# Two more embedding tables looked up on TensorE, and a new order of the work around them

## What was changed

- Tables 2 and 7 (1250 rows each, 10 chunks each) move from the gathered ones to the looked-up ones: 9 tables and 78 chunks a unit where there were 7 and 58; 17 tables are gathered, 272 gathers in all. A tile still has five bankfuls of transposes, the last of two tables.
- A sample's slot in E shrinks from 32 to 27 columns, without pads. The dots of a tile go in two halves, each in its own bank, with one lookup of the next unit between the halves.
- All nine lookups of a unit run during the unit before. The first layer of the MLP of the last unit follows the dots of tile 0, as before; its input is split a little earlier.
- The products of a unit are stored by one transfer (before four) and loaded by 13 (before four). The two tiles of the last unit have each their own store and loads.
- The gathers read their indices from the whole array of ids, without a copy for each unit.
- In the last unit the dense matmuls of the first layer run ahead of the wait for the pairs, and 20 transposes that nobody reads stand between the MLPs of the two last tiles.
- The ids of the lookups are loaded in groups of three tables, and the tables are staged in eight places, three in flight.

```diff
-ONE_HOT = [1, 10, 13, 14, 15, 22, 0]
...
+ONE_HOT = [1, 10, 13, 14, 15, 22, 0, 2, 7]
...
-SLOT = 32
...
+HALVES = 2
...
-ONE_HOT_RING = 12
...
+ONE_HOT_RING = 11
 ACC_BANKS = 4
+STAGES_IN_E = 5
+TABLES_IN_FLIGHT = 3
+WARMING = 20
...
+def prologue_steps():
+    turns = [(j, g) for j in range(TILES_PER_UNIT) for g in range(BANKFULS)]
+    for k in range(ONE_HOT_TABLES):
+        yield "look up", 0, k
+        for j, g in turns[k : k + 1] if k < ONE_HOT_TABLES - 1 else turns[k:]:
+            yield "turn", 0, j, g
+def first_unit_steps(j):
+    lookups = range(0, 4) if j == 0 else range(4, ONE_HOT_TABLES)
+    yield "dots", 0, j, 0
+    yield "look up", 1, lookups[0]
+    yield "dots", 0, j, 1
+    for k in lookups[1:]:
+        yield "look up", 1, k
+def tile_steps(u, j):
+    if u == 0:
+        yield from first_unit_steps(j)
+    elif u == LAST:
+        yield from last_unit_steps(j)
+    elif j == 0:
+        yield "look up", u + 1, 0
+        yield "turn", u, j, 0
+        yield "look up", u + 1, 1
+        yield "turn", u, j, 1
+        yield "turn", u, j, 2
+        yield "look up", u + 1, 2
+        for g in range(3, BANKFULS):
+            yield "turn", u, j, g
+        yield "dots", u, j, 0
+        yield "look up", u + 1, BETWEEN[j]
+        yield "dots", u, j, 1
+        for i in range(H1_CHUNKS):
+            yield "hidden", u - 1, i
+    else:
+        yield "look up", u + 1, 4
+        yield "turn", u, j, 0
+        for i in range(H1_CHUNKS, HIDDEN):
+            yield "hidden", u - 1, i
+        yield "look up", u + 1, 5
+        yield "turn", u, j, 1
+        yield "look up", u + 1, 6
+        yield "scores", u - 1
+        yield "turn", u, j, 2
+        for k in range(7, ONE_HOT_TABLES - 1):
+            yield "look up", u + 1, k
+        for g in range(3, BANKFULS):
+            yield "turn", u, j, g
+        yield "dots", u, j, 0
+        yield "look up", u + 1, BETWEEN[j]
+        yield "dots", u, j, 1
...
+    products = nc.dram_tensor("products_scratch", [P, VECTORS * UNIT_GROUPS], F32).ap()
+    products_last = [
+        nc.dram_tensor(f"products_last{j}", [P, VECTORS * GROUPS], F32).ap() for j in range(TILES_PER_UNIT)
+    ]
...
+    def diagonals(scratch, g):
+        quadrants = scratch.rearrange("(s n) (m g) -> (n m) s g", s=SAMPLES_PER_GROUP, g=g)
+        return quadrants[0 : PAIR_J * ROW_STEP].rearrange("(j k) s g -> j k s g", k=ROW_STEP)
...
+                            pool.wait_ge(ids_landed, 16)
+                            pool.wait_ge(turned_done[j][g], u)
+                        for n in gathers(g):
+                            f = GATHERED[n - 1]
+                            col = (u * TILES_PER_UNIT + j) * FEATURES + f
+                            pool.indirect_dma_start(
+                                out=rows[:, j, n, :], out_offset=None, in_=tables[f],
+                                in_offset=bass.IndirectOffsetOnAxis(ap=ids_all[:, col : col + 1], axis=0),
+                            ).then_inc(rows_landed[j][g], 16)
...
+            def move_unit(u):
+                for b in range(HALVES):
+                    sp.wait_ge(dots_read[b], (u + 1) * TILES_PER_UNIT)
+                if u >= 1:
+                    sp.wait_ge(pairs_landed, u * LOADS)
+                sp.dma_start(products, prods[:].rearrange("p m g -> p (m g)")).then_inc(prods_stored, 16)
+                if u + 2 < UNITS:
+                    load_ids((u + 2) * ID_GROUPS + 1)
+                sp.wait_ge(prods_stored, (u + 1) * 16)
+                if u == 0:
+                    sp.wait_ge(w1_ready, W1_READY)
+                else:
+                    sp.wait_ge(acc_read, ACC_USE["hidden", u - 1, H1_CHUNKS - 1] + 1)
+                for part in range(PAIR_PARTS):
+                    load_pairs(sp, part, products, UNIT_GROUPS, 0, pairs_landed)
...
-                for s in range(SAMPLES_PER_GROUP):
-                    sp.dma_start(
-                        products_store[:, :, s, :], prods[s * SLOT : s * SLOT + VECTORS, :, :]
-                    ).then_inc(prods_stored, 16)
-                free_count = ahead(sp, 0 if is_unit(u, 0) else mlp_use(u - 1) + H1_CHUNKS)
-                sp.wait_ge(prods_stored, (u + 1) * MOVES)
-                wait(sp, acc_read, free_count)
-                for part in range(PAIR_CHUNKS + 1):
-                    load_pairs(sp, part, slice(0, UNIT), pairs_landed)
...
-                for batch in range(BATCHES):
-                    b = batch % 2
-                    wait(pe, dots_read[b], u * READS + (j * BATCHES + batch) // 2)
-                    for x in range(BATCH_GROUPS):
-                        for s in range(SAMPLES_PER_GROUP):
-                            at = (batch * BATCH_GROUPS + x) * P + s * SLOT
-                            last = nc.tensor.matmul(
-                                dots[b][s * SLOT : (s + 1) * SLOT, x, :VECTORS],
-                                E[:, q, j, at : at + SLOT], E[:, q, j, at : at + VECTORS],
-                                start=True, stop=True,
-                            )
...
+                for x in range(HALF_GROUPS):
+                    for s in range(SAMPLES_PER_GROUP):
+                        at = ((half * HALF_GROUPS + x) * SAMPLES_PER_GROUP + s) * VECTORS
+                        vectors = E[:, q, j, at : at + VECTORS]
+                        last = nc.tensor.matmul(
+                            dots[half][s * QUADRANT : s * QUADRANT + VECTORS, x, :VECTORS], vectors, vectors,
+                            start=True, stop=True,
+                        )
+                last.then_inc(dots_done[half], 1)
...
+            def last_first_layer(j):
+                cols = slice(j * P, (j + 1) * P)
+                for i in range(H1_CHUNKS):
+                    step = ("last hidden", j, i)
+                    bank_free(step)
+                    nc.tensor.matmul(
+                        acc_bank(step)[:, :P], w1_dense[:, i * P : (i + 1) * P], dense_t[:, LAST % 2, :, j, :],
+                        start=True, stop=False,
+                    )
+                pe.wait_ge(w1_last_landed, 16)
+                pe.wait_ge(last_landed[j], LOADS)
+                for i in range(H1_CHUNKS):
+                    for c in range(PAIR_CHUNKS):
+                        last = nc.tensor.matmul(
+                            acc_bank(("last hidden", j, i))[:, :P], w1_last[:, c, i * P : (i + 1) * P],
+                            pairs_t[:PAIR_ROWS, c, cols], start=False, stop=(c == PAIR_CHUNKS - 1),
+                        )
+                    last.then_inc(mlp_done, 1)
+            def keep_warm():
+                for i in range(2):
+                    pe.wait_ge(turned_read[i], (TILES * BANKFULS + 1 - i) // 2)
+                for x in range(WARMING):
+                    nc.tensor.transpose(turned[0][:, x % PER_BANK, :], identity[:], identity[:])
...
```

More of the change, by code:

```diff
@@ new lines, in last_unit_steps @@
+def last_unit_steps(j):
+    u = LAST
+    if j == 0:
+        for g in range(BANKFULS):
+            yield "turn", u, j, g
+        yield "dots", u, j, 0
+        yield "hidden", u - 1, 0
+        yield "dots", u, j, 1
+        for i in range(1, H1_CHUNKS):
+            yield "hidden", u - 1, i
+    else:
+        for g in range(BANKFULS - 1):
+            yield "turn", u, j, g
+        yield "hidden", u - 1, H1_CHUNKS
+        yield "turn", u, j, BANKFULS - 1
+        yield "dots", u, j, 0
+        yield "hidden", u - 1, H1_CHUNKS + 1
+        yield "dots", u, j, 1
+        yield "scores", u - 1
@@ new lines, in last_mlp_steps, with all_steps, numbered, first_lookups_after_dots @@
+def last_mlp_steps():
+    for j in range(TILES_PER_UNIT):
+        for i in range(HIDDEN):
+            yield "last hidden", j, i
+        yield "last scores", j
+def all_steps():
+    yield from prologue_steps()
+    for u in range(UNITS):
+        for j in range(TILES_PER_UNIT):
+            yield from tile_steps(u, j)
+    yield from last_mlp_steps()
+def numbered(kinds):
+    return {step: i for i, step in enumerate(s for s in all_steps() if s[0] in kinds)}
+def first_lookups_after_dots():
+    found, tile = {}, None
+    for kind, *x in all_steps():
+        if kind == "dots" and x[2] == 1:
+            tile = (x[0], x[1])
+        elif kind == "look up" and tile is not None:
+            found[tile], tile = tuple(x), None
+    return found
@@ L130, in dlrm_tower @@
     first_chunk = [sum(chunks_of[:k]) for k in range(ONE_HOT_TABLES)]
-    early_chunks = first_chunk[late.start]
     max_chunks = max(chunks_of)
     chunk_kinds = sorted(set(chunks_of))
+    first_hot = {}
+    made = 0
+    for u, k in LOOKUPS:
+        first_hot[u, k] = made
+        made += chunks_of[k]
+    made_for = [
+        first_hot[u, k] + chunks_of[k]
+        for u in range(UNITS)
+        for k in [min((i + 1) * PER_ID_GROUP, ONE_HOT_TABLES) - 1 for i in range(ID_GROUPS)]
+    ]
+    read_for = {
```

(203 more changed lines are left out.)

683 lines of the change are left out of this document (223 added, 460 removed).

## The computation

```python
B, D = 2048, 128                                   # 26 tables of 1000 to 125000 rows
e = stack([tbl_f[ids[:, f]] for f in range(26)], axis=1)
combined = concatenate([dense[:, None, :], e], axis=1)        # 2048 x 27 x 128
interactions = einsum('bnd,bmd->bnm', combined, combined)
pairs = interactions[:, triu_i, triu_j]                       # 351 pairs a sample
h = concatenate([dense, pairs, dense], axis=1)                # 607 columns
h = maximum(h @ W_top1 + b_top1, 0)                           # 512
h = maximum(h @ W_top2 + b_top2, 0)                           # 256
y = h @ W_top3                                                # 1
```

## The kernel as it stood

| | |
|---|---|
| median of 3 runs | 433.22 us |
| the profiled execution | 430.68 us, span 428.9 us |
| TensorE (PE) busy | 330.9 us, 77% |
| TensorE weight loads (PEld) busy | 303.8 us, 71% |
| GpSimd (POOL) busy | 297.2 us, 69% |
| VectorE (DVE) busy | 172.6 us, 40% |
| ScalarE (ACT) busy | 166.5 us, 39% |
| DMA | 46834 packets, 45.02 MB; 32029 packets under 512 B |
| chain that ended last, by engine | POOL 45%, issue 21%, DMA 16%, PE 15% |

### Its profile

One profiled execution on the slowest core, in us unless ns is written; L12 is line 12 of the kernel. 1 busy time (PEld: TensorE's weight loads), 2 busy tenths in 40 slices (PEclk: granted clock), 3 DMA queues, 4 the chain that ended last, 5 costly groups with the idle time before them and its releaser, 6 DMA issues.

```text
span 428.9 us, 13458 instructions
## 1 busy us (share of the span) xinstructions
PE 330.9 (77%) x5924; PEld 303.8 (71%) x5924; DVE 172.6 (40%) x507; ACT 166.5 (39%) x303; POOL 297.2 (69%) x314
## 2 busy tenths in 40 slices
PE   0478459778988798767989698868979698738696
PEld 0477459667978697666978598767969696738685
DVE  1667466724327331814228312914336532601000
ACT  1244235441534244522455135531626263423422
POOL 6778717777777777777777777777777777777110
PEclk9998869896988999986999799988999999866989
DMA  7444923442246223541235324542236223644130
GB/s 170 157 159 156 251 71 104 117 131 52 62 112 166 77 69 101 128 124 52 63 108 138 111 57 112 126 122 55 67 119 163 74 61 112 152 120 87 37 45 11
DMA packets 46834, 45.02 MB, mean 105 GB/s; under 512 B 32029, under 2 KB 37876, under 8 KB 46776
## 3 DMA queue, kind: packets, MB, share of 16 engines
q1 hardware_dynamic: 36952, 24.12, 19.7%
q0 software_dynamic: 9824, 20.04, 18.2%
HBM read 38.15 MB, written 5.98 MB: 103 GB/s over the span
## 4 chain that ended last, share of the span: by engine, by line
POOL 45%; issue 21%; DMA 16%; PE 15%; SPq 1%; DVE 0%; POOLq 0%; ACT 0%; DVEq 0%
POOL rows L402 45%; DMA E<-table_in 9%; PE dots L856 6%; DMA rows<-table_in,idx 6%; PE turned L828 2%; PE acc L812 2%; PE acc L813 2%; PE acc L888 1%; DMA products_scratch<-prods 1%; PE acc L925 1%; PE acc L906 1%; DMA pairs_t<-products_scratch 1%; PE acc L875 1%; SPq L354 0%; SPq L350 0%
## 5 line engine op out<-in xcount | busy, mean ns | idle before, releaser
L402 POOL DMA_INDIRECT rows<-table_in,idx x304 | 294.8, 970 | 102.3 <-issue 101.0
L812 PE MATMUL acc<-one_hot,table_hi 125*128 125x256 f32 x464 | 131.0, 316 | 26.9 <-DVE one_hot L707 26.9
L813 PE MATMUL acc<-one_hot,table_lo 125*128 125x256 f32 x464 | 124.7, 301 | 0.0
L812 PEld LDWEIGHTS acc<-one_hot,table_hi 125*128 125x128 f32 x464 | 98.1, 211 | 31.7 <-issue 18.5
L707 DVE TENSOR_SCALAR one_hot<-ids_spread_early,row_number 125x256 fp32r<-125x256 int32 x256 | 79.8, 383 | 58.9 <-PE acc L813 58.9
L813 PEld LDWEIGHTS acc<-one_hot,table_lo 125*128 125x128 f32 x464 | 98.4, 212 | 0.0
L579 ACT COPY E<-turned 128x512 f32<-128x512 f32 x80 | 84.7, 1112 | 24.9 <-PE turned L828 24.7
L856 PE MATMUL dots<-E 128*32 128x27 f32 x4096 | 57.9, 201 | 37.4 <-issue 28.0
L856 PEld LDWEIGHTS dots<-E 128*32 128x32 f32 x4096 | 48.8, 115 | 47.3 <-issue 38.0
L775 DVE COPY prods<-dots 128x432 f32<-128x432 f32 x16 | 9.7, 608 | 147.3 <-PE dots L856 147.3
L828 PE MATMUL turned<-identity,rows 128*128 128x128 f32 x320 | 51.8, 299 | 21.0 <-DMA rows<-table_in,idx 21.0
(11 more groups left out here) (31 smaller groups left out, 145.2 us busy)
## 6 DMA issues: line engine op xcount, KB each, us to landing
products_scratch<-prods SPq DMA_DIRECT2D x28, 182.2 KB
rows<-table_in,idx POOLq DMA_INDIRECT x304, 2.5
ids_spread_early<-one_hot_ids_in SPq DMA_DIRECT2D x9, 512.0 KB
ids_spread_late<-one_hot_ids_in SPq DMA_DIRECT2D x8, 384.0 KB
E<-table_in SPq DMA_DIRECT2D x6, 500.0 KB
pairs_t<-products_scratch SPq DMA_DIRECT2D x14, 117.0 KB
rows<-dense_in SPq DMA_DIRECT2D x8, 128.0 KB
pairs_t<-products_scratch SPq DMA_DIRECT2D x7, 104.0 KB
```

The lines of the kernel that those rows point to most:

```text
L402: pool.indirect_dma_start(out=rows[:, j, n, :], out_offset=None, in_=tables[f], in_offset=bass.IndirectOffsetOnAxis(ap=idx[:, q, col : col ...
L812: nc.tensor.matmul(bank[:, :UNIT], table_hi[:r, i, :], hot, start=(i == c0), stop=False)
L813: nc.tensor.matmul(bank[:, :UNIT], table_lo[:r, i, :], hot, start=False, stop=(i == c0 + chunks_of[k] - 1)).then_inc(one_hot_used, 1)
```

## Timing with the edit

New time over old: 1.1096, so slower.

The kernel after takes 479.65 us (median of 4 runs, 479.04 to 480.58), the kernel before beside it 433.23 us: a ratio of 1.1096, 95% interval 1.102 to 1.1172. It is 46 us slower. (Ratios are measured with their intervals; they can differ in the third digit from the quotient of the two medians, 1.107 here.)

The account below looks back on a forecast made before the run. TensorE was to become the bound in place of GpSimd's gathers, at 45 to 46 us a unit instead of 48: 433 - 17 (pace) - 6 (tail) - 5 (start and stalls) = 405 us, 387 to 424 in 8 of 10 cases.

Parts of the forecast that it names:

- the pace of the units: Units in mid-kernel: 45 to 46 us a unit where there were 48, so seven units give some 17 us.
- the start and the end of stalls: Ahead of the first unit: two more tables cost about 4 us, gathers had stalled 9 us; 5 us off the sum.
- the tail: End of kernel: one store, loads on two queues, dense matmuls ahead of the wait, warm clock; 6 us shorter.
- the old stalls: TensorE's idle time: 28.0 us before dots expected to stay, 21.0 us before transposes for gathered rows mostly to go.
- a stall that they would cover: Ahead of the first unit: gathers had stalled by 9 us in any case, against about 4 us for two tables.
- stalls that stay: TensorE before dots: 28.0 us idle with nothing to wait for, expected to stay.
- a clock that should come back: First layer, at clock 0.62 behind a wait: fewer waits should restore some clock, counted in the 45 to 46 us.
- TensorE's waits for gathered rows: TensorE before transposes: 21.0 us idle for gathered rows, which should mostly go.
- The rival: TensorE keeps low clock and stalls, chunks cost 0.4 us, lookups starve; about 442 us; slower by over 1%: 0.08.
- starving for one-hots: Lookups on TensorE: their denser order waits for one-hots, with 26.9 us of such waits already before.

## Looking back

### Why the prediction was wrong

The prediction said 405 us, from a bound that moves from GpSimd to TensorE; 479.65 us were measured. Its sum took 17 us off for the pace of the units, 5 for the start and the end of stalls, and 6 for the tail. In the profiles the first dots of unit 1 came 19.4 us later (92.6 to 112.0), the six steps from there to the first dots of unit 7 took 33.6 us more (48.2 to 53.8 us each), and the rest took 3.7 us less.

- **The main cause of the 46 us.** The change puts ScalarE's split of the previous unit's pairs ahead of the last copy into E of tile 0. The dots of every unit from the second on then stand behind a store to DRAM, 13 loads and the split, 15 us in all, of which TensorE idles about 10. With that split alone moved behind the first half of the dots the kernel took 446.15 instead of 479.65 us; with seven tables the same move took it from 453.87 to 422.09. So by the medians it costs 32 to 34 us (the runs at 446.15 spread from 442.87 to 449.54).
- **The step that failed.** The sum took TensorE's work of a unit, added the new chunks and kept the old stalls; it asked of each stall whether it would stay or go, and never what new wait the new order on ScalarE makes. It put at nothing a wait that measured 76.4 us. The code of the change had it, `split_pairs` ahead of `turn_out` of the last bankful, though the printed excerpt of the diff does not show that line. The Trainium skill (PSUM — Partial Sum Buffer, Engine vs sequencer instructions) says that ScalarE's queue is strictly first in, first out. The trace agrees: ScalarE waited until 167.3 us, and the copy whose input was there at 159.4 us started at 168.1.
- **The start was mis-sized.** Two more tables were said to cost 4 us ahead of unit 1, and less than a stall that they would cover. With the split moved in both, nine tables against seven brought the first dots from 56.6 to 66.8 us and unit 1's from 92.0 to 106.0: 14 us. The last table lands at 61.3 us where it did at 43.4, when 11.0 MB have been moved where it was 6.9. Holding the 1.7 MB of weights back changed the time by 2 us (477.43 us), within the intervals; the rest fits the added tables and ids, which have to arrive and to be looked up, but how it divides was not tried.
- **The pace came near, in part by luck.** It was forecast at 45 to 46 us a unit, from 45 us of work for TensorE and stalls that stay. By its own rows those stalls, 28.0 us over 8 units, add 3.5 us, which makes 48 to 49 and no gain; the prediction set them against a clock that should come back, without a number for either. With the split moved and nine tables a step took 46.7 us, set by TensorE (GpSimd waited 34.7 us for transposes), but made up otherwise: 41.1 us busy, at a mean granted clock of 0.97 where the rows before had 0.91, and 5.6 idle. And it buys little. With seven tables and the same move the gathers ran without a gap at 47.9 us a unit, and the dots, which start late and catch up with them, followed each other at 46.2 us. Taking 32 gathers away brought no net gain here: the two tables cost 24.1 us (446.15 against 422.09).
- **The tail was wrong.** It should have been 6 us shorter. From the end of the last dots to the end of the span it is 21.3 us before (407.6 to 428.9) and 22.0 after (456.2 to 478.2). The store is shorter, but the loads are more: SyncE issues seven of them in 5.25 us, where three took 2.25. The other six, meant to run beside them, stand in ScalarE's queue and make the main mistake once more: they are issued from 461.0 to 466.3 us, ahead of the second layer's activation, for which TensorE then waits. No run tried another place for them. Of ScalarE (the issue and the activation) and of TensorE:

```profile
460.97 5.35 ACTq L410 DMA_DIRECT2D pairs_t<-products_last  x6
466.43 0.37 ACT L618 ACTIVATE h_first<-acc,columns 128x128 f32<-128x128 f32 x1 [5.12 <-issue]
...
467.19 0.35 PE L849 MATMUL acc<-columns,h_first 128*128 128x1 f32 x2 [2.27 <-ACT h L618]
```

- **What was right.** TensorE's waits for gathered rows went (21.0 us to none; with seven tables and the later split 10.7 are left), and so did the 9 us gap in the gathers. The kernel with seven tables and the later split, which keeps all else of the change, took 422.09 us, 11.7 less than the kernel before beside it (433.81).
- **The rival was the wrong one.** It named starving for one-hots, and 442 us. That wait rose from 26.9 to 36.5 us; the 76.4 us came elsewhere.

Told from kernel to kernel: all of the change but the two tables and the place of the split gains 11.7 us, the two tables then cost 24.1, and the place of the split 33.5. These are differences of successive medians, so that they add up to the 46 us is no check of them. Taken the other way round, the place of the split costs 31.8 and the tables 25.8.

### What to carry to other kernels

When work is reordered, walk each engine's queue and ask of every wait on a transfer what stands behind it: a split of 0.8 us ahead of a copy that fed TensorE cost some 33 us. Work moved off a bounding engine is only worth something as far as the next bound is away, and its preloading at the start is paid in full before that. A transfer that is cheaper on one side (one store for four) can be dearer on the other (13 loads for four; the way there and back was 1.3 us a unit shorter with four and four): take both together.

### What the runs showed of the hardware

The time to issue a transfer on SyncE's queue differed with the transfer. The one store of 864 KB took 0.33 us to issue and 3.9 to land. Of the 13 loads of 29 KB each took 0.66 to 0.79 us, but the last, and they followed one another, so that issuing them took 9.6 us. The Trainium skill (DMA: Bandwidth & Descriptors, Issuing engines are not separate DMA queues) calls the time on the sequencer to start a DMA usually small beside the DMA itself. That holds for the store; for these small loads the trace says otherwise: the last landed 1.85 us after its issue began, and the issues of all 13 took most of the way.

More lookups cost less than their count. These are the windows from unit 1's first dots to unit 7's of the two kernels with the later split, six units each, nine tables first and then seven (us, busy of PE, PEld, DVE, ACT and POOL, granted clock, DMA share, GB/s):

```profile
105.99:386.21 280.22, 246.60 (x4584) 227.98 (x4584) 144.91 (x454) 116.57 (x234) 194.53 (x203) 0.97 0.36 101
```

```profile
92.00:369.10 277.10, 237.92 (x4372) 217.38 (x4375) 110.92 (x334) 113.58 (x210) 210.15 (x220) 0.88 0.37 101
```

Per unit TensorE is busy 41.1 us in the first and 39.7 in the second, 1.4 us more for 20 chunks, a third more lookups, and four transposes less. At 0.24 us a chunk the 20 chunks were priced at 4.8 us. The granted clock is 0.97 in the first and 0.88 in the second, and busy time times clock, as an estimate of the work at full clock, is 39.8 against 34.8 us: 5.0 us more. So the added work is near its price, and most of it was paid by the clock. Why the clock is granted in one and not in the other was not tried.
